# Releasing the third output store of a two-stage recurrent kernel from its wait on the last two slice loads

## The chip, the cores and the metric

One core of one Trainium2 chip runs the whole kernel. The metric is the device time of one execution in microseconds (us); beside the median of several executions there is one execution with a full profile, whose rows are quoted below.

## The reference

The input `x` is 16 images of 128 channels, 64 rows and 64 columns, in float32. Two layers follow each other, each with a residual. The first is a recurrence down the rows: a normalisation over channels, then an LSTM whose gates are one-dimensional convolutions. The second takes the result as 4096 tokens per image and runs a recurrence over all of them:

```
x = x + conv_lstm(layernorm_over_channels(x))         # scan over the 64 rows
t = tokens(x)                                         # 16 x 4096 x 128
Wx = einsum(layernorm(t), W)
Wx = (Wx - mean) * rsqrt(var + 1e-5) * gamma + beta   # mean, var over all tokens
y  = sigmoid(Wx[t] + y @ V.T)                         # scan over the tokens
out = t + all y
```

## The kernel before

**First stage.** The loop over the 64 rows computes the LSTM and, behind it, `Wx` without its final scaling. SyncE stores each row's first result both into the output tensor `out` and into a scratch tensor, and each row's `Wx` into the scratch tensor `wx_scratch`. Mean and variance of `Wx` exist only once the last row is done.

**Slices.** The 64 columns are cut into eight slices (`ws` = 0 to 7) of eight columns. A slice of `Wx` for all rows is 128 partitions by 32 KB, 4 MB. SBUF has six slots for slices. Slices 5, 6 and 7 are copied within SBUF row by row, in the first stage, into slots that nothing else uses (slots 5, 3 and 4). Slices 0 to 4 are loaded from `wx_scratch` into slots 0, 1, 2, 0, 1 (`slot_of`, line 65). So slices 3 and 4 go where slices 0 and 1 were.

**Second stage.** The recurrence runs over the 4096 tokens in parallel for the 64 rows and 16 images: a warm-up of 12 steps from the last columns, then eight steps for each of the eight slices. The 64 rows are split in five parts `q`, whose work is interleaved. A step of a part is a matmul on TensorE (line 460), a multiply-add on VectorE that brings in `Wx` (`z`, line 902) and a sigmoid on ScalarE that overwrites the slice's columns in place (line 637), which counts up `y_done[q]`. The warm-up reads the kept slices 6 and 7. VectorE runs slices 0 to 4 in one loop and 5 to 7 in another (lines 908 to 916). In the first of them it waits, before each slice, until that slice's load is counted in `slice_in` (line 912).

**Stores.** When all columns of a slice are done, GpSimd issues one transfer that adds the slice from SBUF onto what `out` holds in memory (line 720), 4 MB each, eight in all, counted in `slice_out[ws]`. They go through GpSimd's own software queue, q0. GpSimd has no other work by then, and it issues them in order; an issue does not wait for the store before it.

**Loads.** SyncE issues the loads, line 280, through queue q1, one at a time. The load of slice 3 (in slot 0) waits for `slice_out[0]`, the one of slice 4 (slot 1) for `slice_out[1]`, and both for TensorE having read the old columns:

```
for ws in range(FIRST_KEPT):
    if ws:
        sp.wait_ge(slice_in, 16 * ws)
    if ws >= RING:
        sp.wait_ge(slice_out[ws - RING], 16)
        for q in range(Q):
            sp.wait_ge(vy_done[q], WARM + (ws - RING + 1) * SW)
    load_slice(ws, 0 if ws else H - 2, H, slice_in)
```

RING is 3 and FIRST_KEPT is 5, so the wait that the change touches (lines 717 and 718) stands before the store of slice 2 and asks for all five loads. After the last column VectorE, TensorE and the others make a short comparison (lines 919 to 931) and the kernel ends when the last store has landed.

Of the kernel before, what the change touches and what calls it, by code (L numbers as in the profile page):

```python
# [48 lines left out]
RING, FIRST_KEPT = 3, 5  # L49
# [15 lines left out]
def slot_of(ws):  # L65

    return ws % RING + RING * (ws // FIRST_KEPT)
# [24 lines left out]
def build(nc, x_d, xt_d, wis_d, wss_d, bis_d, bss_d, wf_d, v_d, gamma_d, beta_d, out_d, force_exact=False):  # L92
# [4 lines left out]
    with ctx:  # L97
        def sem(name):
            return ctx.enter_context(nc.semaphore(name))
# [91 lines left out]
        early_in, slice_in = sem("early_in"), sem("slice_in")  # L191
# [11 lines left out]
        def rows(engine, row):  # L203


            def one(t):
                row(Row(t // PERIOD, t % PERIOD), stats1=0 <= t + 3 < H, spread1=0 <= t + 2 < H, ln1=0 <= t + 1 < H,
                    gates=0 <= t < H, tokens=0 <= t - 1 < H, ln2=0 <= t - 2 < H, late=0 <= t - 3 < H, t=t)
            for t in range(-LEAD, H + 3):
                one(t)  # L210
# [439 lines left out]
        @block.gpsimd  # L650
        def _(pool):

            nc.gpsimd.memset(ident, 1.0).then_inc(ident_one, 1)
            pool.wait_ge(ident_one, 1)
            nc.gpsimd.affine_select(ident, ident, [[-1, C]], channel_multiplier=1, compare_op=ALU.is_equal,
                                    fill=0.0).then_inc(ident_ready, 1)
            pool.wait_ge(constants, 1)

            def root(r, spread1, tokens):
                if spread1:  # L660
                    pool.wait_ge(var_done[1], r.count(1, 3))
                if tokens:
                    pool.wait_ge(var_done[2], r.count(1))
                nc.gpsimd.tensor_tensor(token[r.p][:, :, 0, :], var[r.p], halves, ALU.pow).then_inc(rs_done, 1)  # L664

            def normalize(r, ln, src):
                pool.wait_ge(bc_in[ln], r.count(16, 16))
                shape = (lambda v: v) if ln == 2 else (lambda v: v.rearrange("c (g n) -> c g n", g=G))
                nc.gpsimd.tensor_tensor(normed[ln], shape(src), shape(bc[ln][:, 1, :]), ALU.subtract).then_inc(centred[ln], 1)  # L669
                pool.wait_ge(centred[ln], r.count(1, 1))  # L670
                nc.gpsimd.tensor_tensor(normed[ln], normed[ln], shape(bc[ln][:, 0, :]), ALU.mult).then_inc(normed_done[ln], 1)  # L671

            def by_pair(v):
                return v.rearrange("c (g j b) -> c g j b", g=G, b=GB)

            def differences(r):

                pool.wait_ge(normed_done[1], r.count(1, 1))
                nc.gpsimd.tensor_tensor(diffs.rearrange("c (g n) -> c g n", g=G), padded[:, :, GB:], padded[:, :, 0:N],  # L679
                                        ALU.subtract).then_inc(diff_done, 1)  # L680

            def row(r, stats1, spread1, ln1, gates, tokens, ln2, late, t):
                ahead, before, two = r + 1, r + -1, r + -2
                if t < 0 and spread1:
                    root(r, spread1, tokens)
                if ln2:
                    normalize(two, 2, x1[two.p])
                if ln1:
                    pool.wait_ge(x_in[ahead.slot], ahead.fourth(16, 16))
                    if t is None or t >= 0:  # L690
                        pool.wait_ge(nlo_done[1], ahead.count(2))
                    normalize(ahead, 1, x_ring[ahead.slot])
                    differences(ahead)
                if t >= 0 and (spread1 or tokens):
                    root(r, spread1, tokens)
                if ln2:
                    pool.wait_ge(nhi_done[2], two.count(1, 1))
                    nc.gpsimd.tensor_tensor(yn[1], normed[2], yn[0], ALU.subtract).then_inc(nlo_done[2], 1)  # L698
                if ln1:
                    pool.wait_ge(nhi_done[1], ahead.count(2, 1))  # L700
                    nc.gpsimd.tensor_tensor(by_pair(xe[ahead.p][1]), even, by_pair(xe[ahead.p][0]),  # L701
                                            ALU.subtract).then_inc(nlo_done[1], 1)
                    pool.wait_ge(nhi_done[1], ahead.count(2, 2))
                    nc.gpsimd.tensor_tensor(xd[ahead.p][1], diffs, xd[ahead.p][0], ALU.subtract).then_inc(nlo_done[1], 1)  # L704
            rows(pool, row)


            pool.wait_ge(bn_step, 2)
            nc.gpsimd.tensor_tensor(bn_s, bn_t, half, ALU.pow).then_inc(bn_step, 1)


            for p in range(2):
                pool.wait_ge(x1_out[p], 32 * H // 2)
            for ws in range(SLICES):
                for q in range(Q):
                    pool.wait_ge(y_done[q], WARM + (ws + 1) * SW)
                if ws == RING - 1:
                    pool.wait_ge(slice_in, 16 * FIRST_KEPT)
                s = slot_of(ws)
                pool.dma_start(out_d[:, ws, :, :].rearrange("c h n -> c (h n)"), slices[:, s * SLOT:(s + 1) * SLOT],  # L720
                               accum_op=ALU.add, max_dma_last_dim=2048).then_inc(slice_out[ws], 16)
            for ws in range(SLICES):
                pool.wait_ge(slice_out[ws], 16)
# [251 lines left out]
```

## Time and profile before

| | us |
|---|---|
| median of 3 runs | 1784.7 (1783.0 to 1785.25) |
| time of the profiled execution | 1783.65 |
| its span in the profile | 1781.9 |
| start of the span to the first store's issue | 1585.7 |
| first store's issue to the end of the span | 196.2 |

TensorE is busy for 91% of the span, but that is the first stage: the two stages have different limits, and the change lies in the last 165 us or so, behind the end of slice 2's columns. There the views of the DMA queues by stretch say more than the shares over the whole span. In these views "q0 software_dynamic" is GpSimd's queue of output stores and "q1 hardware_dynamic" is SyncE's queue, here the slice loads. The share of a queue is the time its packets took, divided by 16 engines' stretch, and it can exceed 100%.

### The profile page before, as it was taken

The numbers are of one execution on the slowest core, as the hardware profiler recorded it, in microseconds if no ns is written. First come the engines' busy times: TensorE is split into PE (matmuls) and PEld (weight loads), VectorE is DVE, ScalarE is ACT, GpSimd is POOL, SyncE is SP. The second block draws the span as 40 slices with busy tenths as digits, with TensorE's granted clock in tenths as the row PEclk, the third lists the DMA queues.
The fourth block names the chain that finished last, engine by engine and source line by source line (L and its number), as shares of the span: only waits on it lengthen the run. The fifth ranks groups of instructions, "written<-read, shape, count | busy, mean of one in ns | idle before, by whom it ended". The sixth has DMA issues, their size and how long they took to land.

```text
span 1781.9 us, 38247 instructions
## 1 busy us (share of the span) xinstructions
PE 1629.2 (91%) x13823; PEld 1414.8 (79%) x13823; DVE 1241.3 (70%) x4013; ACT 1288.2 (72%) x2242; POOL 1306.6 (73%) x594
## 2 busy tenths in 40 slices
PE   2999999999999999999999999999999998397760
PEld 1888888888888888888888888888888887285650
DVE  8777777777777777777777777777777766496760
ACT  3777777777777777777777777777777776396760
POOL 6788888888888888888888888888888885200100
PEclk9999999999999999999999999999999999598885
DMA  5466666666666666666666666666666653769999
GB/s 175 167 223 223 216 210 210 210 217 223 221 203 211 205 216 223 223 219 210 209 211 214 223 218 215 206 205 212 223 223 221 212 172 117 273 160 271 202 208 196
DMA packets 318270, 373.98 MB, mean 210 GB/s; under 512 B 46480, under 2 KB 268048, under 8 KB 301072
## 3 DMA queue, kind: packets, MB, share of 16 engines
q1 hardware_dynamic: 300432, 336.69, 55.7%
q0 software_dynamic: 16512, 33.55, 10.4%
q8 instruction: 105, 1.72, 0.4%
q10 hardware_dynamic: 1152, 1.45, 0.2%
q14 instruction: 69, 0.57, 0.1%
HBM read 223.75 MB, written 135.32 MB: 202 GB/s over the span
## 4 chain that ended last, share of the span: by engine, by line
PE 87%; DMA 4%; DVE 4%; ACT 1%; issue 1%; POOL 0%; ACTq 0%; DVEq 0%; POOLq 0%; SPq 0%
PE gate_ps L399 56%; PE s_ps L377 19%; PE q_ps L426 5%; PE gate_ps L460 4%; PE p_ps L412 3%; DMA out<-slices 2%; PE p_ps L460 1%; DMA wx_scratch<-slices 1%; DVE gate_ps L902 1%; DMA slices<-wx_scratch 1%; DVE slices L790 0%; DVE slices L798 0%; ACT slices L637 0%; DMA slices<-xt 0%; DVE extra L889 0%
## 5 line engine op out<-in xcount | busy, mean ns | idle before, releaser
L399 PE MATMUL gate_ps<-slices 128*128 128x256 f16 x9120 | 1112.5, 273 | 5.9 <-ACT gate_ps L582 4.4
L399 PEld LDWEIGHTS gate_ps<-slices 128*128 128x128 f16 x9120 | 893.3, 98 | 136.7 <-ACT gate_ps L582 7.6
L377 PE MATMUL s_ps<-slices 128*128 128x256 f16 x3048 | 418.4, 274 | 11.5 <-POOL slices L701 11.5
L669 POOL TENSOR_TENSOR slices<-slices 128x1024 f32<-128x1024 f32 x128 | 302.6, 2364 | 113.3 <-DMA slices<-stats_scratch 113.2
L593 ACT ACTIVATE gate_ps<-gate_ps,extra 128x512 f32<-128x512 f32 x384 | 287.5, 749 | 131.1 <-PE gate_ps L399 131.1
L377 PEld LDWEIGHTS s_ps<-slices 128*128 128x128 f16 x3048 | 299.1, 98 | 47.3 <-issue 11.6
L671 POOL TENSOR_TENSOR slices<-slices 128x1024 f32<-128x1024 f32 x128 | 302.4, 2363 | 10.0
L582 ACT COPY gate_ps<-s_ps 128x512 f32<-128x512 f32 x512 | 287.8, 562 | 2.0 <-PE s_ps L377 1.9
L664 POOL TENSOR_TENSOR slices<-slices 128x16 f32<-128x16 f32 x67 | 194.4, 2902 | 112.4 <-DVE slices L810 112.4
L826 DVE TENSOR_TENSOR gate_ps<-gate_ps,extra 128x512 f32<-128x512 f32 x128 | 89.6, 700 | 153.8 <-ACT gate_ps L593 153.8
L821 DVE TENSOR_TENSOR extra<-gate_ps,extra 128x512 f32<-128x512 f32 x128 | 88.5, 692 | 122.3 <-ACT gate_ps L593 122.1
L679 POOL TENSOR_TENSOR slices<-slices 128x1024 f32<-128x1024 f32 x64 | 151.3, 2364 | 5.0
L606 ACT ACTIVATE extra<-extra 128x512 f32<-128x512 f32 x128 | 80.8, 631 | 96.5 <-DVE extra L822 96.5
L830 DVE TENSOR_TENSOR q_ps<-gate_ps,extra 128x512 f32<-128x512 f32 x128 | 89.5, 700 | 83.5 <-ACT extra L613 83.5
L574 ACT ACTIVATE slices<-q_ps,extra 128x512 f32<-128x512 f32 x128 | 87.0, 679 | 82.9 <-PE q_ps L426 77.1
L704 POOL TENSOR_TENSOR slices<-slices 128x1024 f16<-128x1024 f32 x64 | 137.1, 2143 | 3.4 <-ACT slices L549 3.4
L902 DVE SCALAR_TENSOR_TENSOR gate_ps<-slices,extra,gate_ps 128x208 f32<-128x208 f32 (+1 forms) x300 | 113.3, 438 | 36.6 <-DMA slices<-wx_scratch 20.4
L698 POOL TENSOR_TENSOR slices<-slices 128x1024 f16<-128x1024 f32 x64 | 136.6, 2134 | 1.2 <-ACT slices L532 1.2
L720 POOL DMA_DIRECT2D out<-slices x8 | 16.9, 2234 | 161.0 <-ACT slices L637 110.3
L460 PE MATMUL gate_ps<-slices,extra 128*128 (+1 forms) x504 | 109.2, 360 | 25.4 <-ACT slices L637 23.7
L798 DVE BATCH_NORM_STATS2 slices<-p_ps 128x6 f32<-128x128 f32 x512 | 114.0, 285 | 19.0 <-PE p_ps L412 18.9
L426 PE MATMUL q_ps<-slices,extra 128*128 128x512 f16 x384 | 106.4, 387 | 19.7 <-POOL slices L698 16.1
(94 smaller groups left out, 1931.8 us busy)
## 6 DMA issues: line engine op xcount, KB each, us to landing
slices<-stats_scratch SPq DMA_DIRECT2D x128, 1024.0 KB, 5.1
slices<-xt SPq DMA_DIRECT2D x64, 512.0 KB, 7.6
slices<-x SPq DMA_DIRECT2D x64, 512.0 KB, 3.7
out<-slices SPq DMA_DIRECT2D x64, 512.0 KB, 4.9
x_scratch<-slices SPq DMA_DIRECT2D x64, 512.0 KB, 5.8
wx_scratch<-slices SPq DMA_DIRECT2D x128, 256.0 KB, 4.7
out<-slices POOLq DMA_DIRECT2D x8, 4096.0 KB, 45.5
slices<-wx_scratch SPq DMA_DIRECT2D x4, 4096.0 KB, 13.0
```

Source lines behind the costliest of these rows:

```text
L377: last = nc.tensor.matmul(s_ps[k % 2][:, 0:HALF].rearrange("c (j b) -> c j b", b=GB), w, v, start=(n == 0), stop=(n == len(parts) - 1))
L399: last = nc.tensor.matmul(pairs(gate_ps[k][:, :], q), w, v, start=False, stop=(n == len(steps) - 1), skip_group_check=True)
L426: last = nc.tensor.matmul(q_ps[:, :], w, v, start=(n == 0), stop=(n == len(parts) - 1))
L460: nc.tensor.matmul(by_row(z_ps[q][:, 0:y.shape[1] * B]), v_sb, y, start=True, stop=True).then_inc(vy_done[q], 1)
L582: nc.scalar.copy(gate_ps[k][:, :].rearrange("c (j q b) -> c j q b", q=2, b=GB), pairs).then_inc(copy_done, 1)
L593: nc.scalar.activation(gate_ps[k][:, :], gate_ps[k][:, :], ACT.Sigmoid, bias=bias[:, b:b + 1], scale=unscale[:, b:b + 1]).then_inc(done, 1)
L664: nc.gpsimd.tensor_tensor(token[r.p][:, :, 0, :], var[r.p], halves, ALU.pow).then_inc(rs_done, 1)
L669: nc.gpsimd.tensor_tensor(normed[ln], shape(src), shape(bc[ln][:, 1, :]), ALU.subtract).then_inc(centred[ln], 1)
L671: nc.gpsimd.tensor_tensor(normed[ln], normed[ln], shape(bc[ln][:, 0, :]), ALU.mult).then_inc(normed_done[ln], 1)
L679: nc.gpsimd.tensor_tensor(diffs.rearrange("c (g n) -> c g n", g=G), padded[:, :, GB:], padded[:, :, 0:N], ALU.subtract).then_inc(diff_done, 1)
L698: nc.gpsimd.tensor_tensor(yn[1], normed[2], yn[0], ALU.subtract).then_inc(nlo_done[2], 1)
L704: nc.gpsimd.tensor_tensor(xd[ahead.p][1], diffs, xd[ahead.p][0], ALU.subtract).then_inc(nlo_done[1], 1)
```

## The change

The condition before the store of slice 2 is removed, so that this store is issued when its columns are done, as the other seven are:

```diff
             for ws in range(SLICES):
                 for q in range(Q):
                     pool.wait_ge(y_done[q], WARM + (ws + 1) * SW)
-                if ws == RING - 1:
-                    pool.wait_ge(slice_in, 16 * FIRST_KEPT)
                 s = slot_of(ws)
                 pool.dma_start(out_d[:, ws, :, :].rearrange("c h n -> c (h n)"), slices[:, s * SLOT:(s + 1) * SLOT],
                                accum_op=ALU.add, max_dma_last_dim=2048).then_inc(slice_out[ws], 16)
```

## Rows read from the trace of the kernel before

**Rows 1.** The page: span, busy time, stores and slice loads of the whole kernel.
```profile
span 1781.9 us, 38247 instructions
PE 1629.2 (91%) x13823; PEld 1414.8 (79%) x13823; DVE 1241.3 (70%) x4013; ACT 1288.2 (72%) x2242; POOL 1306.6 (73%) x594
...
out<-slices POOLq DMA_DIRECT2D x8, 4096.0 KB, 45.5
```
**Rows 2.** Timeline from 1715 us to the end: last store issue, last instruction.
```profile
1722.54 2.11 POOL L720 DMA_DIRECT2D out<-slices  x1 [14.21 <-ACT slices L637]
...
1726.36 0.16 DVE L929 TENSOR_SCALAR extra<-p_ps 128x1 int32<-128x1 f32 x1 [0.68 <-PE p_ps L481]
```
**Rows 3.** GpSimd's timeline: the store issues before the last (start, duration, line).
```profile
1585.72 2.28 POOL L720 DMA_DIRECT2D out<-slices  x1 [39.01 <-ACT slices L637]
1601.66 2.08 POOL L720 DMA_DIRECT2D out<-slices  x1 [13.66 <-ACT slices L637]
1654.45 4.22 POOL L720 DMA_DIRECT2D out<-slices  x2 [50.71 <-DMA slices<-wx_scratch]
1673.51 2.09 POOL L720 DMA_DIRECT2D out<-slices  x1 [14.84 <-ACT slices L637]
```
**Rows 4.** DMA view, 1660:1770 us: stores alone.
```profile
GB/s 207 204 203 203 206 208 205 208 207 207 210 206 209 206 207 209 206 211 204 211 206 206 209 206 211 206 211 206 207 209 207 209 205 212 206 207 209 206 210 205
...
q0 software_dynamic: 11201, 22.78, 112.8%
```
**Rows 5.** DMA view, 1776:1782 us, in 40 slices of 0.15 us: the end.
```profile
GB/s 218 218 218 191 218 218 218 218 218 205 205 218 218 191 191 205 205 191 218 137 164 137 96 82 55 55 41 27 27 0 0 0 0 0 0 0 0 0 0 0
...
q0 software_dynamic: 368, 0.72, 65.7%
```
**Rows 6.** DMA view, 1636:1642 us, in 40 slices of 0.15 us: store 1 ends.
```profile
GB/s 218 218 205 218 218 218 205 218 205 218 137 205 218 218 218 164 218 218 205 218 205 218 218 205 178 96 55 55 55 55 41 41 27 14 0 0 0 0 0 0
...
q0 software_dynamic: 428, 0.84, 76.8%
```
**Rows 7.** DMA view, 1640:1654 us, in 40 slices of 0.35 us: the second load alone.
```profile
GB/s 53 41 29 6 0 0 0 1030 281 187 0 0 655 749 94 0 1030 374 94 843 562 94 94 936 468 0 843 562 94 281 1030 187 0 843 562 94 0 0 0 0
...
q1 hardware_dynamic: 144, 4.19, 73.5%
q0 software_dynamic: 28, 0.05, 1.8%
...
slices<-wx_scratch SPq DMA_DIRECT2D x1, 4096.0 KB, 12.2
```
**Rows 8.** DMA view, 1654:1660 us, in 40 slices of 0.15 us: the stores resume.
```profile
GB/s 0 0 0 0 0 0 0 0 0 0 0 0 0 0 0 0 0 0 0 0 27 109 109 109 96 96 82 109 137 177 205 164 191 150 150 164 137 191 205 218
...
q0 software_dynamic: 207, 0.42, 51.2%
```
**Rows 9.** DMA view, 1614:1628 us: first load beside the second store.
```profile
q1 hardware_dynamic: 141, 4.19, 70.4%
q0 software_dynamic: 426, 0.87, 33.8%
```
**Rows 10.** SyncE's timeline: issues of the loads of slices 3 and 4.
```profile
1611.44 0.33 SPq L280 DMA_DIRECT2D slices<-wx_scratch  x1
...
1641.66 0.33 SPq L280 DMA_DIRECT2D slices<-wx_scratch  x1
```
**Rows 11.** VectorE's timeline: first work on slices 3 and 4, after their loads.
```profile
1628.95 1.46 DVE L902 SCALAR_TENSOR_TENSOR gate_ps<-slices,extra,gate_ps 128x208 f32<-128x208 f32 x4 [12.33 <-DMA slices<-wx_scratch]
...
1654.19 1.46 DVE L902 SCALAR_TENSOR_TENSOR gate_ps<-slices,extra,gate_ps 128x208 f32<-128x208 f32 x4 [8.12 <-DMA slices<-wx_scratch]
```
**Rows 12.** ScalarE's timeline: last column of slice 2, last column of slice 3.
```profile
1616.76 0.41 ACT L637 ACTIVATE slices<-p_ps,extra 128x192 f32 x1
...
1646.21 0.41 ACT L637 ACTIVATE slices<-p_ps,extra 128x192 f32 x1
```
**Rows 13.** Line 720 in the whole trace: issue durations, and issue to landing.
```profile
L720 POOL DMA_DIRECT2D out<-slices x8: 2082/2087/3064, 1585.7 to 1722.5; - x8
...
DMA to landing us min/median/max: 25.3/45.5/58.3
```
**Rows 14.** Windows of 2 us: busy time of each engine, TensorE's granted clock, DMA share, GB/s.
```profile
1602.00:1604.00 2.00, 1.53 (x10) 1.36 (x9) 1.41 (x5) 1.58 (x6) 1.75 (x1) 1.00 1.12 206
...
1632.00:1634.00 2.00, 2.00 (x7) 1.95 (x7) 1.24 (x4) 1.15 (x3) 0.00 (x0) 0.50 1.11 205
1634.00:1636.00 2.00, 2.00 (x13) 1.75 (x11) 1.88 (x6) 1.63 (x5) 0.00 (x0) 0.99 1.12 207
...
1660.00:1662.00 2.00, 2.00 (x9) 1.96 (x9) 1.31 (x4) 1.26 (x4) 0.00 (x0) 0.66 1.14 209
```

## The prediction

> **What bounds the kernel now.** I began with the page [rows 1]. Its busy shares describe the first stage and say nothing of the end, so I went to the last instructions. The last instruction of any engine starts at 1726.4 us [rows 2], yet the span is 1781.9 us [rows 1]. The last 55 us belong to transfers: the last store was issued at 1722.54 [rows 2] and landed 58.3 us later, the longest time of the eight [rows 13], so at 1780.8. A chain of waits that starts from the last instruction misses this. The reader should therefore ask what the store queue q0 did, and when it was empty.
>
> With stores alone, q0 moved 22.78 MB in 110 us, evenly [rows 4]. That is 207.1 GB/s, so one store of 4.194 MB takes 20.25 us. The last data moved at 1780.4 (29 slices of 0.15 us from 1776), after falling off over 1.5 us [rows 5]. Before this unbroken stretch lies a hole. Stores 0 and 1 were issued at 1585.72 and 1601.66; then GpSimd sat idle for 50.7 us, released by a slice load, and issued stores 2 and 3 together from 1654.45 [rows 3]. The data of store 1 ended at 1641.1, also after a fall of 1.5 us [rows 6], and store data came again at 1657.0, rising to full rate over some 3 us [rows 8]. So q0 was empty for 15.9 us, and from then on it never was: six stores of 20.25 us are 121.5 us, and 1657.0 to 1780.4 is 123.4 us. The rest of 1.9 us is the rise and the fall. **The store queue sets the end, from 1657 on.**
>
> **The change, part by part.** *Store 2 comes earlier.* The last column of slice 2 is done at 1617.2 [rows 12]. The other issues follow the last column closely, so I expect store 2's issue near 1617.7 instead of 1654.45. An issue holds GpSimd 2.1 us, at most 3.1 us [rows 13]; store 2 is ready near 1620, 20 us ahead of the end of store 1's data, and nothing else is queued on GpSimd. Store 3 follows when slice 3 is done, at 1646.6 [rows 12]. I cost both issues at nothing; the stores in front of them in q0 are the cover, and if it went, each would cost the 2.6 us from an issue (1654.45) to its first data (1657.0) [rows 3, 8]. While store 1 was issued, all DMA together went on at 206 GB/s [rows 14], so writing its descriptors cost the running store nothing to be seen.
>
> *What the hole was worth.* In bytes: from 1640 to 1654 q0 moved 0.05 MB, worth 0.2 us of 14; from 1654 to 1660 it moved 0.42 MB, worth 2.0 us of 6 [rows 7, 8]. Lost: 13.8 + 4.0 = 17.8 us of store time.
>
> *What the load of slice 4 now takes from q0.* SyncE issues it when store 1 has landed, at 1641.66 [rows 10], and that does not move: store 1 is ahead of store 2 in the same queue, and load 3, for which SyncE waits as well, is in use from 1628.95 [rows 11]. But load 4 had the DMA engines for itself, and now store 2 runs beside it. The nearest row is load 3 beside store 1: from 1614 to 1628 the load moved 4.19 MB and q0 0.87 MB, worth 4.2 us of 14, so the load cost the stores 9.8 us [rows 9]. Bounds: the load's packets held the engines for 70.4% of 14 us = 9.9 us where stores reach a share of 112.8% [rows 4, 9], so a perfect interleave would cost 9.9 / 1.128 = 8.7 us; if q0 stood still while load 4's data moves, 29 slices of 0.35 us [rows 7], it would be 10.2 us. I take 9.8, since that is the same pair of transfers.
>
> *The sum.* By bytes the gain is 17.8 - 9.8 = 8.0 us. By the ends: store 1's data ends at 1641.1, plus 9.8, plus six stores at 20.25, gives 1772.4 against 1780.4, again **8.0 us**. With the bounds of the load's cost it is 7.6 to 9.1 us; if the fall of 1.5 us at the end doubles, since the engines run eight stores without a pause, 6.5 us.
>
> *A wait gets longer.* Load 4 will land later. Alone it was in use 12.5 us after its issue (1654.19), load 3 beside a store 17.5 us after (1628.95) [rows 10, 11]. So slice 4 starts near 1659.2, 5 us late, and VectorE's stall there grows from 8.1 to some 13 us. The columns of slices 4 to 7 and the last store's issue move by 5 us, to about 1727.5, and the comparison ends near 1731.5. Does q0 notice? It needs store 4 after store 3, at 1772.4 - 4 x 20.25 = 1691.4. The issue of store 4 came 19.3 us after slice 4's start (1673.51 - 1654.19) [rows 3, 11], and data comes 2.6 us later: 1659.2 + 21.9 = 1681.1. The slack is 10.3 us and grows by 4 us with each slice, since q0 takes 20.25 us for one and its columns 16.3 us (1673.51 to 1722.54 is three slices) [rows 2, 3]. TensorE's clock is no danger either: after the stall of 12.3 us it stood at 1.2 GHz (0.50) in 1632:1634 and was back at 2.4 GHz in the next window; after the 8.1 us stall it rose within 1660:1662 [rows 11, 14]. A restart costs a us or two of that slack.
>
> No engine seems to lag behind the others: the fall at the end of a run of stores takes 1.5 us after the first two and 1.5 us after six [rows 5, 6].
>
> The Trainium skill ("DMA: Bandwidth & Descriptors", section "Latency and other measured facts", DMA engines 7 and 15) has these two as usually slower than the rest, for transfers with software-written descriptors. By that rule an unbroken run would end in a growing lag; the trace disagrees, with 1.5 us both times, and the sum by the rule is that of rival B.
>
> **The rivals.** *B, lagging engines.* If the 1.5 us of fall after two stores [rows 6] were a lag that adds up and that the hole let them catch up, eight stores in a row would end with 6.0 us, 4.5 more than seen. Gain 3.5 us: 1781.2 us. For it: the pause goes. Against it: six stores showed no more than two. Chance 0.04.
>
> *C, load 4 queues behind store 2.* If its data came only when store 2's had gone, at 1641.1 + 20.25 = 1661.4, slice 4 could start 11.7 us later (as from 1642.45, its first data before [rows 7], to 1654.19), at 1673.1. Store 4's data would start at 1695.0, past the 1691.4 that q0 wants, and four stores and the 1.9 us end at 1777.9. Gain 2.5 us: 1782.2 us. For it: two stores are now in the queue during the load. Against it: load 3 was issued with nearly all of store 1, 20 us, still ahead, and was in use after 17.5 [rows 10, 11]. Chance 0.05.
>
> *D, slower.* The same mechanism once more: store 3, issued near 1647, also passes the load. Then slice 4 starts at 1693.4, store 4's data at 1715.3, and the end is 1715.3 + 81.0 + 1.9 = 1798.2: slower by 17.8 us, 1802.5 us. The place is VectorE's wait for load 4. It starts to eat the gain when slice 4 starts after 1669.5 (1691.4 - 21.9), and the kernel gets slower after 1675.6 (1780.4 - 82.9 - 21.9), 16 us later than I expect. Against it the rows of C. Chance 0.02.
>
> *E, nothing changes.* Something else could hold store 2 until near 1654, such as a queue that takes no third store while the first ones are unfinished. Against it: when the last store was issued, in 2.11 us, 57.9 us of store data were still to come, 2.9 stores with its own [rows 2, 5]. 1784.7 us. Chance 0.03.
>
> *F, more gain.* If load and store did not share the engines, the whole 17.8 us would come back: 1766.9 us. Against it: load 3 cost q0 9.8 us [rows 9]. Chance 0.02.
>
> The Trainium skill speaks against F as well ("DMA: Bandwidth & Descriptors", section "Issuing engines are not separate DMA queues"): transfers of any issuing engine end up on the same 16 DMA engines. By that rule only idle time can be won; the trace agrees, at 9.8 us for load 3.
>
> **How the numbers follow.** The main case, a gain of 8.0 us, has 0.84. The profiled execution took 1783.65 us, 1.05 below the median; against it the forecast is 1775.65, against the median 1784.7 it is **1776.7 us**, which I give. Its own range is a gain of 6.5 to 9.1 us, 1775.6 to 1778.2, and the runs lie up to 1.7 below and 0.55 above their median. I take 1774.6 at the low end, and 1781.2 at the high end, to reach B. A measurement of this kernel can tell 0.2%, 3.6 us, from no change, so faster means below 1781.1. Faster: the main case, F and an edge of B, 0.87. Same: B, C and E, 0.10 after their edges. Slower: D and a little for what I don't see, 0.03.
>
> **What would show it.** In the profile after: store 2's issue near 1617.7; q0 without a hole from 1590 to the end of data near 1772.4; q0 losing some 9.8 us to load 4; load 4 issued near 1641.7 and slice 4 started near 1659; the last store issued near 1727.5, landing some 46 us later instead of 58.3. I would be wrong if slice 4 started after 1670, if stores alone ran below 207 GB/s, or if the fall at the end lasted several us.

## The result and the profile after

The changed kernel takes 1775.19 us (median of 5 runs, 1774.82 to 1775.52) against 1784.7 us (5 runs, 1782.79 to 1785.25): a ratio of 0.995, 95% interval 0.9935 to 0.9965. Run once more on another occasion beside the kernel before it took 1775.35 us against 1783.53: 0.9955 (0.9941 to 0.9968). The forecast was 1776.7 us, in a range of 1774.6 to 1781.2.

GpSimd's timeline of the changed kernel (start, duration, line; the code has two lines less, so 720 is now 718) answers to [rows 2, 3]:

```profile
1585.52 2.28 POOL L718 DMA_DIRECT2D out<-slices  x1 [38.88 <-ACT slices L637]
1601.46 2.08 POOL L718 DMA_DIRECT2D out<-slices  x1 [13.66 <-ACT slices L637]
1617.53 2.08 POOL L718 DMA_DIRECT2D out<-slices  x1 [13.99 <-ACT slices L637]
1647.01 2.11 POOL L718 DMA_DIRECT2D out<-slices  x1 [27.39 <-ACT slices L637]
1676.76 2.09 POOL L718 DMA_DIRECT2D out<-slices  x1 [27.64 <-ACT slices L637]
...
1725.81 2.11 POOL L718 DMA_DIRECT2D out<-slices  x1 [14.26 <-ACT slices L637]
```

Store 2 is issued at 1617.53 instead of 1654.45, store 3 at 1647.01. All issues are now released by ScalarE, none by a load. The ones from slice 4 on come 3.3 us later than before (1676.76 against 1673.51).

The DMA view of the changed kernel over 1636:1642 us, in 40 slices of 0.15 us, answers to [rows 6]:

```profile
GB/s 218 205 205 191 218 205 205 218 191 218 205 218 205 205 191 205 205 218 218 205 218 205 205 164 219 219 205 205 218 218 205 191 205 177 219 218 218 205 218 205
```

Where store 1 ended and the rate fell to 0 within 1.5 us, store 2 now follows with no gap. The next view, 1640:1660 us in slices of 0.5 us, covers what [rows 7, 8] showed:

```profile
GB/s 217 197 213 209 205 205 213 209 205 213 561 692 4 639 471 16 901 197 156 893 66 369 745 0 512 602 16 831 266 156 827 131 61 193 201 217 205 209 213 205
...
q0 software_dynamic: 1044, 2.13, 57.7%
q1 hardware_dynamic: 144, 4.19, 49.2%
```

The load of slice 4 appears at 1645 and is through by 1656. Stores moved 2.13 MB in 20 us, worth 10.3 us at 207.1 GB/s [rows 4], so they lost 9.7 us to the load. Before, they lost 17.8 us in these 20 us [rows 7, 8]. The difference is 8.1 us.

VectorE's first work on slices 3 and 4 answers to [rows 11]:

```profile
1628.78 1.46 DVE L900 SCALAR_TENSOR_TENSOR gate_ps<-slices,extra,gate_ps 128x208 f32<-128x208 f32 x4 [12.37 <-DMA slices<-wx_scratch]
...
1657.59 1.47 DVE L900 SCALAR_TENSOR_TENSOR gate_ps<-slices,extra,gate_ps 128x208 f32<-128x208 f32 x4 [11.76 <-DMA slices<-wx_scratch]
```

Slice 3 starts as before. Slice 4 starts 3.4 us later, after a longer stall (11.8 us instead of 8.1): the price of the overlap, paid where it costs nothing. The end is again the store queue. DMA view, 1766:1774 us, in slices of 0.2 us, and the page's first line:

```profile
GB/s 205 205 205 225 195 215 205 215 184 225 215 205 195 215 205 215 205 215 205 195 225 174 164 113 92 61 51 51 51 20 0 0 0 0 0 0 0 0 0 0
```

```profile
span 1773.5 us, 38246 instructions
```

The last data moves at 1772.0 instead of 1780.4 [rows 5]: 8.4 us earlier, as much as the spans differ (1781.9 and 1773.5). A measure that leaves out what the first stage takes is the time from the first store's issue to the end of the span: 188.0 us (1773.5 - 1585.5) instead of 196.2, so 8.2 us less. It is used again below.

### The profile page after: what moved, and what is told of

Read it like the earlier page. It is cut to its first block, busy times and chain, and to the rows that moved or that the text cites. A ratio compares the mean times of both kernels' runs of the same rounds, so it can differ in the third digit from the quotient of the medians.

```text
span 1773.5 us, 38246 instructions
## 1 busy us (share of the span) xinstructions
PE 1628.6 (92%) x13823; PEld 1411.7 (80%) x13823; DVE 1241.5 (70%) x4013; ACT 1287.5 (73%) x2242; POOL 1305.8 (74%) x594
## 4 chain that ended last, share of the span: by engine, by line
PE 87%; DMA 4%; DVE 4%; ACT 1%; issue 1%; POOL 0%; DVEq 0%; ACTq 0%; POOLq 0%; SPq 0%
PE gate_ps L399 56%; PE s_ps L377 19%; PE q_ps L426 5%; PE gate_ps L460 4%; PE p_ps L412 3%; DMA out<-slices 2%; DVE gate_ps L900 1%; DMA slices<-wx_scratch 1%; DMA wx_scratch<-slices 1%; PE p_ps L460 1%; DVE slices L788 0%; DVE slices L796 0%; ACT slices L637 0%; DMA slices<-xt 0%; DVE p_ps L900 0%
## 5 line engine op out<-in xcount | busy, mean ns | idle before, releaser
L377 PE MATMUL s_ps<-slices 128*128 128x256 f16 x3048 | 418.3, 274 | 11.5 <-POOL slices L701 11.5
L718 POOL DMA_DIRECT2D out<-slices x8 | 16.9, 2114 | 164.4 <-ACT slices L637 164.4
```

Of the source, the lines that this page charges most:

```text
L377: last = nc.tensor.matmul(s_ps[k % 2][:, 0:HALF].rearrange("c (j b) -> c j b", b=GB), w, v, start=(n == 0), stop=(n == len(parts) - 1))
```

## The experiments

The theory: the end is set by the store queue. It is the start of the first store, plus 20.25 us for each store, plus 9.8 us for each load beside them, plus every hole. The rivals deny one part of it each: that it is the holes, that an issue may be late for nothing, that the load shares the engines with the stores. Except for the diffs shown, all kernels are the changed one or the one before. The kernel before was run again beside them. Its time was 1783.41 us (15 runs) beside the runs "store 2 waits for load 3 only", "load 4 after store 2", "load 4 after store 3" and "load 4 cut, without the wait"; 1783.60 us (9 runs) beside "larger pieces, with the wait"; and 1783.53 us (9 runs) beside the other four.

**Store 2 waits for load 3 only.**

```diff
+                if ws == RING - 1:
+                    pool.wait_ge(slice_in, 16 * (FIRST_KEPT - 1))
```

> The wait stays, but asks for the load of slice 3 only (64 instead of 80). Theory (the store queue's data sets the end; an issue costs nothing while a store ahead of it still has data to move): store 2 is issued near 1629 us instead of 1617.5, 12 us before store 1's data ends at 1641.1, so no hole and 1775.2 us, as without the wait. Rival (the wait itself, or an issue beside load 3, matters): a time between 1775.2 and 1784.7, about 1780 if the gain goes with how early store 2 is issued.

Measured: 1775.64 us (1774.7 to 1776.27), ratio to before 0.9953 (0.9939 to 0.9967). GpSimd's timeline:

```profile
1629.68 2.08 POOL L720 DMA_DIRECT2D out<-slices  x1 [25.54 <-DMA slices<-wx_scratch]
1647.69 2.11 POOL L720 DMA_DIRECT2D out<-slices  x1 [15.92 <-ACT slices L637]
```

The store is issued 12 us later than in the changed kernel, and a load is its releaser again, but the time is the changed kernel's. A wait on this line is harmless when it ends early enough before the last data of store 1, here some 12 us before.

**The wait for all loads, one store later.**

```diff
+                if ws == RING:
+                    pool.wait_ge(slice_in, 16 * FIRST_KEPT)
```

> The wait for all loads stands before the store of slice 3 instead of slice 2. Theory: store 3 is issued when load 4 has landed, near 1657.8 instead of 1647, and store 2 has data to move until 1671, so nothing is lost: 1775.2 us. Rival (GpSimd behind on its issues, or two stores needed in the queue beside the load): 2 to 8 us more.

Measured: 1775.3 us (1774.83 to 1776.88), ratio 0.9953 (0.9939 to 0.9966). GpSimd's timeline:

```profile
1618.99 2.08 POOL L720 DMA_DIRECT2D out<-slices  x1 [13.99 <-ACT slices L637]
1659.60 2.11 POOL L720 DMA_DIRECT2D out<-slices  x1 [38.52 <-DMA slices<-wx_scratch]
```

The very condition that the change removed, with a stall on GpSimd of 38.5 us, costs nothing here, because store 2 covers it. One store in the queue beside the load is enough here.

**Load 4 after store 2.**

```diff
                     sp.wait_ge(slice_out[ws - RING], 16)
+                    if ws == FIRST_KEPT - 1:
+                        sp.wait_ge(slice_out[2], 16)
```

> The change, and in addition SyncE holds load 4 until store 2 has landed (rival C of the prediction by force, with the load beside store 3). Theory: store 2's data ends at 1661.4, load 4 issued near 1662, slice 4 starts 16 us later at 1678, store 4 is issued 19.3 us later and its data comes at 1699.7, while store 3 has ended at 1691.3. A hole of 8 us, end of data at 1782.6, time near 1785.9 us. Rival (the sum of the transfers alone sets the end, since the same bytes move): 1775.2 us.

Measured: 1785.42 us (11 runs, 1784.5 to 1786.83), ratio 1.0011 (1.0002 to 1.002). GpSimd's timeline:

```profile
1646.96 2.11 POOL L720 DMA_DIRECT2D out<-slices  x1 [27.43 <-ACT slices L639]
1695.14 2.09 POOL L720 DMA_DIRECT2D out<-slices  x1 [46.06 <-ACT slices L639]
```

and its DMA view over 1655:1705 us, in slices of 1.25 us:

```profile
GB/s 208 208 208 205 206 206 206 280 357 437 444 446 446 446 446 446 64 208 208 205 206 206 210 210 210 206 208 175 30 0 0 0 7 0 51 170 205 205 198 205
```

The load runs from about 1664 to 1675, and store 3 is in the queue beside it. The hole has moved to 1691 to 1697.5: store 3 is through and store 4's columns are not done. All transfers of the changed kernel are there, nothing more moves, and the time is 10 us longer. The sum of the transfers alone does not set the end.

**Load 4 after store 3.** The same edit with `slice_out[3]`.

> The change, and in addition SyncE holds load 4 until store 3 has landed (rival D by force). Theory: store 3's data ends at 1681.6, the load runs alone and is in use at 1694.7, store 4's data comes at 1716.6, end of data 1799.5, time near 1802.8 us. Rival (sum of transfers alone): 1775 to 1785 us.

Measured: 1802.42 us (1802.18 to 1802.71), ratio 1.0104 (1.0089 to 1.012). DMA view over 1675:1725 us, in slices of 1.25 us:

```profile
GB/s 206 208 210 208 143 13 367 131 498 419 446 419 472 419 184 0 0 0 0 0 0 0 0 0 0 0 0 0 0 0 7 0 49 152 192 206 203 206 205 202
```

Now the load runs alone and then nothing moves for over 20 us, while slice 4 is computed. This was the prediction's case of a slower kernel (D), forced. Its total of 1802.5 us was met, but that owes something to luck: D meant 17.8 us more than a kernel before of 1784.7 us, and measured are 19.0 us more than the 1783.4 us of the kernel before beside it.

**Load 4 cut to 2 of its 64 rows, without and with the wait.** The computation of slice 4 then starts from what lies in the slot; the rest is the changed kernel, or the kernel before.

```diff
-                load_slice(ws, 0 if ws else H - 2, H, slice_in)
+                load_slice(ws, 0 if ws else H - 2, H if ws < FIRST_KEPT - 1 else 2, slice_in)
```

> The change, with load 4 cut to 2 of its 64 rows, so that slice 4 is computed from what lies in the slot. Theory: the load costs the store queue 9.7 us for 4 MB, so 0.3 us here: 9.4 us less than with the change, 1765.9 us, VectorE's stall before slice 4 gone, and q0 without a hole. Rival (load 4 moves in time that the stores cannot use, so it costs them nothing): 1775.2 us.

> The kernel before, wait and all, with load 4 cut to 2 of its 64 rows. Theory (the hole of 17.8 us is 9.8 us of load data and 8.0 us of latencies around it: the load's issue and landing, the store's issue, the rise): the load lands about 2.2 us after 1641.7, store 2 is issued near 1644.1 and its data comes at 1646.7, end of data 1646.7 + 123.4 = 1770.1, time 1773.4 us. So the wait still costs 7.5 us against the 1765.8 us of the same cut without the wait. Rival (what the wait costs is the time in which the load's data moves without stores): without that data the wait costs little, 1766 to 1768 us.

Measured: without the wait 1765.84 us (1765.36 to 1766.37), ratio 0.99 (0.9885 to 0.9915); with it 1773.81 us (1772.64 to 1775.08), ratio 0.9944 (0.993 to 0.9957). The first number prices the load: taking away 31/32 of it saves 9.5 us (from the 1775.35 us of the changed kernel, run once more below), so the whole costs 9.8 us, as the row of load 3 had said [rows 9]. The second is the instructive one. Nearly all data of the load is gone, and the wait still costs 8.0 us. From the first store's issue to the end of the span it is 7.6 us: 186.1 against 178.5 us. GpSimd's timeline with the wait, and the DMA view over 1636:1666 us in slices of 0.75 us:

```profile
1645.86 2.08 POOL L720 DMA_DIRECT2D out<-slices  x1 [40.72 <-ACT slices L637]
1649.00 2.11 POOL L720 DMA_DIRECT2D out<-slices  x1 [1.06 <-ACT slices L637]
```

```profile
GB/s 210 205 205 213 208 210 167 63 33 0 22 153 0 0 0 0 35 63 177 180 183 210 213 210 191 205 208 210 191 208 208 205 199 197 213 208 208 197 210 210
...
slices<-wx_scratch SPq DMA_DIRECT2D x1, 128.0 KB, 2.1
```

Store 1 falls off until 1642.8, the small load shows around 1644, the store is issued at 1645.86 and its data comes from 1648, at full rate after 1651. Those 8 us are the fall, the completion that SyncE sees, the load's issue and landing, GpSimd's issue and the rise. Hardly any of them is the load's data, which is 0.13 MB. The view names ScalarE as the releaser of the issue at 1645.86, but ScalarE had finished slice 2 some 27 us before: it was the load's completion. (The starts in this run are 1.4 us later than in the first traces, from the first stage on.)

**The changed kernel once more.**

> The changed kernel itself once more, beside the kernel before on the same chip. Theory: the term of 8.0 us was right and the 9.5 us between the first medians is scatter of the runs of before: 7.6 to 8.5 us. Rival: a gain outside the second stage makes up 1 to 2 us: 9 to 10 us again.

Measured: 1775.35 us (1774.93 to 1776.39) against 1783.53, a gain of 8.2 us. From the first store's issue to the end of the span it took 187.7 us, against 188.0 in the first profile and 196.2 before. So the gain lies behind the first store, and none in the first stage is needed.

**Larger pieces in the stores.** The queue's rate is the term that is left, so this is the one edit aimed at a better kernel, on the changed kernel and on the one before:

```diff
-                               accum_op=ALU.add, max_dma_last_dim=2048).then_inc(slice_out[ws], 16)
+                               accum_op=ALU.add, max_dma_last_dim=8192).then_inc(slice_out[ws], 16)
```

> The change, with the store's transfers cut into pieces of up to 8192 instead of 2048. Theory A (a store alone is bound by bytes: 207 GB/s written with as much read, 414 in all, near the 428 GB/s of a load alone): at most 3% of 162 us of store time, 1770 to 1775.2 us. Rival B (each packet has a price of its own): larger packets make the stores faster than that, below 1770 us.

> The kernel before, with its wait, and the stores' transfers in pieces of up to 8192. Theory (packet size and hole are separate terms of one queue: 0.7 us for each store, and a hole that the packet size does not touch): six stores behind the hole and two ahead of it, less 5.6 to 6 us, 1777.5 to 1778 us; the change on top of it is worth 8 us as ever. Rival (with larger packets the load has to wait longer for its turn, so that the hole is worth less or the wait even pays): within 4 us of the 1769.3 us without the wait.

Measured: without the wait 1769.32 us (1768.71 to 1770.44), ratio 0.992 (0.9907 to 0.9934), the fastest of all; with it 1776.18 us (1775.81 to 1776.6), ratio 0.9959 (0.9945 to 0.9972). DMA view without the wait, 1660:1760 us, stores alone, and the page's line of the queue:

```profile
q0 software_dynamic: 2700, 21.46, 103.1%
```

```profile
q0 software_dynamic: 4224, 33.55, 9.2%
```

21.46 MB in 100 us are 214.6 GB/s instead of 207.1, so a store takes 19.5 us instead of 20.25: 0.7 us eight times is 5.7 us, and 6.0 us were measured (1775.35 to 1769.32). The median falls on the side of a price for each packet, 0.7 us below the bound of 1770 us, but two of the five runs lie above that bound. Against it, a store that adds has to read what it adds to: 214.6 GB/s written with as much read is 429 in all, and a load alone shows 428 in the DMA view of the kernel before over 1538:1587 us, in slices of 1.2 us:

```profile
GB/s 273 56 164 102 242 31 106 1 428 428 428 428 428 428 428 435 0 0 428 294 428 455 395 428 401 428 161 27 0 0 0 0 0 0 0 0 0 0 0 0
```

That is what a limit by bytes would give. Which of the two it is stays open. With the larger pieces the wait is worth 6.9 us, where it was 8.2 with the small ones. The theory had a hole that the size of the pieces does not touch, and 1777.5 to 1778 us for the kernel with the wait; that part missed. In its DMA view over 1636:1660 us the kernel with the wait has

```profile
q0 software_dynamic: 203, 1.53, 34.5%
...
slices<-wx_scratch SPq DMA_DIRECT2D x1, 4096.0 KB, 12.1
```

so its stores moved 1.53 MB, worth 7.1 us of 24, and lost 16.9 us. Less 9.8 for the load that is 7.1 us, which fits the 6.9. The loss is 0.9 us less than the 17.8 us of before. Most of that lies between the store's issue and its first data: 1.9 us here (1651.8 to 1653.7) against 2.6 before [rows 3, 8]. The issue itself now takes 1.3 us instead of 2.1; that this is the reason was not tested.

The row of the issue, and the DMA view over 1650:1656 us in slices of 0.15 us, in which the first data that moves is the store's:

```profile
1651.82 2.59 POOL L720 DMA_DIRECT2D out<-slices  x2 [49.16 <-DMA slices<-wx_scratch]
```

```profile
GB/s 0 0 0 0 0 0 0 0 0 0 0 0 0 0 0 0 0 0 0 0 0 0 0 0 218 601 55 0 0 0 55 55 164 164 0 218 218 273 0 273
```

## Why the prediction was right, and where it missed

- *The store queue sets the end; the hole is what the change removes.* Held. The views after have no hole, and the runs with load 4 held back show the time growing as soon as a hole comes back elsewhere. The stores alone kept their rate, which was one of the signs named: 20.75 MB in 1660:1760 us, 207.5 GB/s.

```profile
q0 software_dynamic: 10213, 20.75, 112.9%
```

- *The hole was worth 17.8 us, the load takes 9.8 back.* Held: 9.7 us in the profile after, and 9.8 us from the cut load. The cut load with the wait shows the rest by itself: 8.0 us by the medians, 7.6 us by the profiles.
- *Issues cost nothing.* Held, and more widely than was said: a store issued 12 us later, or one held by the old condition 11 us longer, changes nothing.
- *The load of slice 4 lands later, without effect.* The direction held, the size missed. It landed 15.7 us after its issue, not the 17.2 of load 3, and slice 4 started at 1657.6 and not 1659.2: this term was taken from load 3 and was 1.6 us too large. The last store was issued at 1725.8, not 1727.5. The slack of 10 us covers either value.
- *The size.* 8.4 us by the spans and 8.2 us on the second occasion meet the term of 8.0 us. The first medians gave 9.5 us. The kernel before is the one whose runs spread, 1782.5 to 1785.3 us, and its later medians lie 1.1 to 1.3 us below 1784.7, the number that the forecast hung on. So the forecast was 1.5 us too high mostly by the scatter of that anchor: the other forecast, from the time of the profiled execution, was 1775.65 us.
- *Lagging engines (B).* Not seen: after eight stores in a row the fall lasts from 1770.2 to 1772.0, 1.8 us, against 1.5 before. Rival B had 6.0 us and an end at 1781.2. The Trainium skill ("DMA: Bandwidth & Descriptors", section "Latency and other measured facts") calls DMA engines 7 and 15 usually slower. A lag of theirs that adds up from store to store does not show here: the 1.8 us are all that eight stores left.
- *C and D.* They did not happen: slice 4 started at 1657.6, before the 1669.5 from which it would cost. Forced, D cost about what was worked out, 1802.4 for 1802.5 us, in part by luck, as said above. C cost more: the run after store 2 measured 1785.4, where 1785.9 was worked out for that run but 1782.2 for C in the prediction. C had slice 4 start 11.7 us after store 2's data, as if the load ran alone; in the run the load landed 15.2 us after its issue, beside store 3.
- *F, no sharing.* Refuted by the cut load: the load costs the stores its full 9.8 us.

## What to carry to other kernels

When a queue of transfers sets the end, ask when it was empty, and count in bytes what it lost. A wait that empties it costs the whole chain of completion, issue, first data and rise, some 8 us here, even if what is waited for is tiny. The same wait one item later cost nothing here. And look past the last instruction: in the kernel before 55 us of transfers lay behind it, and the DMA views show them.

## What the hardware showed unexpectedly

A load of few large packets passes a store of many small ones. Beside a store, load 4 landed in 15.7 us against 12.2 alone, and once its data moved the store stood almost still. The counts of packets suggest how. The view of the changed kernel over 1640:1660 us has this line as well:

```profile
DMA packets 1188, 6.32 MB, mean 316 GB/s; under 512 B 22, under 2 KB 22, under 8 KB 1060
```

The 128 packets of 8 KB and more are the load's data, 32 KB each; its other 16 carry next to nothing. They run from 1645 to 1656. In the other 9 us the store, at 207.1 GB/s and 2 KB each, moves some 909 of its 1044 packets, which leaves 135 beside the load's 128: about one for one, but 2 KB against 32 KB. With pieces of 8 KB load 4 needed 19.2 us to land, and the DMA view of that kernel over 1614:1628 us, where load 3 runs beside store 1, has

```profile
q1 hardware_dynamic: 119, 3.90, 66.4%
q0 software_dynamic: 135, 1.11, 38.1%
```

again near one for one, now with four times the bytes for the store in each turn. That the engines go round their queues and change only between packets is a rule of the Trainium skill ("DMA: Bandwidth & Descriptors", section "SWDGE vs HWDGE vs iDMA"); these counts agree with it, if each packet of the profile, up to 32 KB here, is one turn. By such turns a load is not held up by the stores that wait behind the running one in their queue, as rival C supposed, and load 4 landed after 15.7 us with two stores in the queue.

Turns are not all of it. Alone, load 4 shows its first data about 1 us after its issue [rows 7, 10]. Beside the store it was issued at 1641.55, by SyncE's timeline,

```profile
1641.55 0.33 SPq L280 DMA_DIRECT2D slices<-wx_scratch  x1
```

and its first data lies in the slice from 1645.0, some 3.5 to 4 us later. So most of the 3.5 us by which it lands later pass before its first packet. What it waits for there was not tried.

Load 3 lands later than load 4 does beside a store, though both are 4 MB beside a store of 2 KB pieces (17.2 us before, against 15.7 after). In the views of the changed kernel the data of load 3 appears over some 11.5 us and that of load 4 over some 10.5, which is 1 of the 1.5 us between them. Why these two differ was not tried and stays open.
